# A graph network on one core: where the node batches stand among the edge passes, and how the edge tiles' r and z gates are multiplied

## The chip, the cores and the metric

One core of one Trainium2 chip runs the whole program; the other cores are idle. The metric is the device time in microseconds (us) of one execution, all four layers together. The kernel before was run three times: 5075.84, 5076.3 and 5077.25 us, so the median is 5076.3 us.

## The reference, cut to what matters

A graph of 100,000 nodes with 64 features each and 25,000 edges, sorted by destination. Four layers follow one another, each added to its input (the residual) and layer-normalised:

```python
x = _layernorm(x + attention_layer(x, edge_attr_16, src, dst))    # L0: softmax over each destination's edges
x = _layernorm(x + three_sage_layers(x, src, dst))                # L1: mean of sources, two products, norm, relu
x = _layernorm(x + two_gru_rounds(x, edge_attr_4, src, dst))      # L2: summed messages, a GRU cell, twice
x = _layernorm(x + mlp_messages(x, edge_attr_32, src, dst))       # L3: mean of MLP messages, one product
```

The part that the change touches in arithmetic is the GRU cell of L2, with `a` the summed messages and `h` the state:

```python
r = sigmoid(a @ W_ih[r] + b_ih[r] + h @ W_hh[r] + b_hh[r])
z = sigmoid(a @ W_ih[z] + b_ih[z] + h @ W_hh[z] + b_hh[z])
n = tanh(a @ W_ih[n] + b_ih[n] + r * (h @ W_hh[n] + b_hh[n]))
h = (1 - z) * n + z * h
```

All values are 32-bit floats. A node without an incoming edge receives no message, so its value is a function of its own features alone.

## The kernel before, in words

**Two kinds of work.** For every node the kernel computes the whole chain of layers as if no edge arrived ("node" work): 98 node tiles of 1024 nodes, taken in 49 batches of two. For the destinations of edges it computes the real thing ("edge" work): 25 edge tiles (TE = 25) of 1024 edges, in nine passes, and the last pass scatters its result over the rows that the node work wrote. A tile is 128 partitions by 512 columns: two strands of edges, one on partitions 0 to 63 and one on 64 to 127 (the 64 features), so weights are block-diagonal 128 by 128 matrices. A tile product is one 128x512 product, which the trace shows as two MATMUL records.

**The passes** (`PHASES`, lines 65 to 81) are src, d0 (attention), d1, d2, d3 (sage layers), d4, d5 (GRU rounds), d6a and d6b. Pass d(k+1) gathers, for each edge, the state of its source from the table in memory that pass d(k) wrote, so a pass can't gather before the last tile of the pass before it is stored: POOL waits in `table_ready` for the stores, then gathers tile after tile with eight indirect transfers each (`gather_tile`, line 1635; `last_gather`, line 1694, for d6a), four row buffers ahead at most. Before d1, POOL also waits for `src_slot`, the list of source rows, which DVE computes at lines 1207 to 1212, behind all of its d0 work. d6b has no node work: its 25 tiles of scatters are issued by POOL.

**Order of the work.** Every engine runs the same hand-written order (`take_turns`, `each_step`). The edge tiles of a pass go in pairs; a pair is a generator of "rounds" (10 in src, 9 in d0, 3 in d1 and d2, 4 in d3 and d4, 5 in d5, 3 in d6a), and a node batch is one of 9 rounds (norm 0, three sage layers, norm 4, two gates rounds, norm 5, row product). Within a step the last round of a pair or batch is issued together with the first of the next, and the node rounds are spread evenly between the edge rounds. `STEP` says how many groups of four tiles and how many node batches a step has: (1, 2) in src and d0, (2, 1) in d1 to d5 and d6a. Twenty-four tiles go in such steps; the last tile is a step of its own, with `last_batches` node batches beside it, one in src to d5 and none in d6a. That is 13 batches in src, 13 in d0, 4 in each of d1 to d5 and 3 in d6a. An engine takes its rounds strictly in this order, so nothing of the next pass is issued on PE, ACT or DVE before the batch of the last step has been issued.

**SP** (`each_step_of_sp`) issues the loads and stores: the edge tiles' loads two tiles ahead, the next node batch's rows as soon as the one before has been turned in (`next_nodes`), and a node batch's output once its row norm is done (`store_nodes`).

**A gates round of an edge tile pair** (`gates` with `msg` set, lines 508 to 520 on PE, 723 to 730 on ACT, 1033 to 1060 on DVE): on PE, for each of the two tiles, r into bank PA from the state and from the message (two tile products), then the same for z into bank PB, so eight products at L492; then for each tile the state's part of n into PA (L516, after r's sigmoid has read the bank) and the message's part of n into PB (L519, after z's sigmoid). ACT makes two sigmoids per tile (L726, L728) and a tanh (L730). The node batches' gates have no message part and keep their form.

**Weights** are loaded at the start by many small transfers, every other one on SP (L1361) and on ACT; the first PE instruction waits for all of them.

The lines that matter are these:

```python
STEP = {"src": (1, 2), "d0": (1, 2), "d1": (2, 1), ..., "d5": (2, 1), "d6a": (2, 1), "d6b": (1, 0)}
last_batches = lambda ph: min(STEP[ph][1], 0 if ph == "d6a" else 1)
```

## Time and profile before

| What | us |
|---|---|
| median of three runs | 5076.3 (5075.84 to 5077.25) |
| the profiled execution's own time | 5064.72 |
| its span in the profile | 5062.9 |
| PE busy | 3992.9 (79% of the span) |
| DVE busy | 3144.8 (62%) |
| ACT busy | 2668.3 (53%) |
| POOL busy | 2488.1 (49%) |
| PE's share of the chain that ended last | 56%, then issue 13%, DVE 11%, POOL 9%, ACT 8% |

The times of the kernel's runs and the profiled execution are not the same execution: the profiled one took 11.6 us less than the median. PE is the TensorE matmul engine, PEld its weight loads, DVE VectorE, ACT ScalarE, POOL GpSimd and SP SyncE. The granted clock is the share of TensorE's full clock that it was given in a stretch. A line of a window has its start and end, its length, the busy time and (in brackets) the instructions of PE, PEld, DVE, ACT and POOL, then the granted clock, the DMA engines' share and GB/s. A line of a timeline has start, duration, engine, line, operation, output and inputs, and in square brackets the idle time before it and what ended it. Busy time of a pipelined matmul engine includes the fill of the pipeline, so a busy PE isn't necessarily at its peak.

### The profile page before, as it was taken

Reading aid. Unit: us, or ns where it says so; the run is one execution under the profiler, and the core shown is the slowest. Engines: PE = TensorE matmul, PEld = TensorE weight load, DVE = VectorE, ACT = ScalarE, POOL = GpSimd, SP = SyncE. Lnnn points to the kernel's source line nnn. Section 1 sums busy time; section 2 is a strip of 40 time slices with the busy share of each in tenths; the row PEclk is TensorE's granted clock in tenths of the full one; section 3 lists DMA queues with packets and bytes.
Section 4 is the critical chain, followed back from the end, with each engine's and each line's share of the span. In section 5 each row is a group of like instructions: output and inputs, shape, how many; then the busy total and the mean of one; then the engine's idle time right before and its main releaser. Section 6 shows DMA issues by size and latency. Waiting matters only on the chain.

```text
span 5062.9 us, 54139 instructions
## 1 busy us (share of the span) xinstructions
PE 3992.9 (79%) x11433; PEld 1896.2 (37%) x11433; DVE 3144.8 (62%) x4618; ACT 2668.3 (53%) x3962; POOL 2488.1 (49%) x2768
## 2 busy tenths in 40 slices
PE   4888888898777877776988879978887788788631
PEld 2434434443333333333434434434443334344431
DVE  3766766666777777765767767755565555555431
ACT  2666666666566665663545556644444444455300
POOL 5243243334777666306746746444414343177376
PEclk9999999999999989998999999999999899899865
DMA  4211111111222323218956635433323333144431
GB/s 57 49 58 47 52 56 46 56 46 42 73 73 67 78 53 77 72 33 112 159 100 160 156 103 157 146 82 91 103 80 87 81 104 95 51 108 110 133 103 43
DMA packets 615025, 430.46 MB, mean 85 GB/s; under 512 B 429039, under 2 KB 431769, under 8 KB 614839
## 3 DMA queue, kind: packets, MB, share of 16 engines
q1 hardware_dynamic: 462409, 360.73, 24.0%
q0 software_dynamic: 76800, 64.99, 8.0%
q10 hardware_dynamic: 75650, 3.08, 1.6%
q14 instruction: 129, 1.06, 0.1%
q8 instruction: 37, 0.61, 0.0%
HBM read 252.17 MB, written 180.01 MB: 85 GB/s over the span
## 4 chain that ended last, share of the span: by engine, by line
PE 56%; issue 13%; DVE 11%; POOL 9%; ACT 8%; SPq 1%; DMA 1%; ACTq 0%; POOLq 0%; DVEq 0%
PE PA L492 22%; PE PB L483 13%; PE PB L492 7%; POOL rows L1635 5%; PE PA L516 4%; POOL out L1707 3%; PE PA L462 2%; DVE R L1038 2%; PE PA L469 1%; PE PB L477 1%; ACT R L719 1%; ACT L710 1%; ACT R L721 1%; DVE Z L987 1%; ACT R L730 1%
## 5 line engine op out<-in xcount | busy, mean ns | idle before, releaser
L1635 POOL DMA_INDIRECT rows<-table,gi x1000 | 980.0, 980 | 383.0 <-issue 280.7
L483 PE MATMUL PB<-R,mean_block 128*128 128x512 f32 x1726 | 896.7, 635 | 128.4 <-ACT R L719 112.7
L719 ACT ACTIVATE R<-PA,bcent 128x512 f32<-128x512 f32 x863 | 582.1, 687 | 683.8 <-PE PA L492 668.1
L721 ACT ACTIVATE R<-PB,eps 128x512 f32<-128x512 f32 x863 | 593.2, 687 | 331.5 <-PE PB L483 331.5
L1635 POOL DMA_INDIRECT rows<-in_x,gi x600 | 596.4, 994 | 212.6 <-issue 170.7
L987 DVE SCALAR_TENSOR_TENSOR X<-PA,bcent,R 128x512 f32<-128x512 f32 x419 | 312.4, 750 | 561.4 <-ACT R L721 550.5
L492 PE MATMUL PA<-Y,wcentred 128*128 128x512 f32 x888 | 480.1, 642 | 116.3 <-DVE Y L1030 104.0
L483 PEld LDWEIGHTS PB<-R,mean_block 128*128 128x128 f32 x1726 | 291.3, 196 | 720.5 <-issue 544.6
L1038 DVE SCALAR_TENSOR_TENSOR R<-PA,bias,R 128x512 f32<-128x512 f32 x296 | 220.9, 750 | 498.3 <-PE PA L516 291.2
L987 DVE SCALAR_TENSOR_TENSOR Z<-PA,bcent,R 128x512 f32<-128x512 f32 x444 | 331.1, 746 | 286.4 <-ACT R L721 285.8
L1587 POOL COPY gi<-src_slot 128x8 int32 (+1 forms) x125 | 28.9, 232 | 803.3 <-PE PA L469 342.8
L492 PE MATMUL PA<-X,centre 128*128 128x512 f32 x592 | 326.5, 653 | 96.7 <-ACT X L770 96.7
L730 ACT ACTIVATE R<-R,bias 128x512 f32<-128x512 f32 x296 | 212.9, 722 | 232.1 <-DVE R L1038 127.6
L710 ACT ACT_TABLE_LOAD x246 | 315.6, 1283 | 4.4
L462 PE MATMUL PA<-wcentred,X 128*128 128x128 f32 x984 | 169.2, 315 | 172.0 <-DVE AG L1300 167.7
L492 PE MATMUL PB<-X,wraw 128*128 128x512 f32 x592 | 288.1, 603 | 5.1 <-ACT R L721 1.6
L492 PEld LDWEIGHTS PA<-Y,wcentred 128*128 128x128 f32 x888 | 167.1, 202 | 333.0 <-issue 266.6
L1019 DVE TENSOR_SCALAR Z<-Z,bias 128x512 f32<-128x512 f32 x444 | 253.3, 571 | 37.3
L726 ACT ACTIVATE R<-PA,gate_b 128x512 f32<-128x512 f32 x296 | 198.4, 685 | 147.6 <-PE PA L492 145.6
L492 PE MATMUL PA<-Y,wraw 128*128 128x512 f32 x296 | 183.8, 746 | 108.9 <-DVE Y L1055 89.8
L1707 POOL DMA_INDIRECT out<-rows_o,gv x200 | 207.8, 1039 | 106.3 <-issue 55.0
L728 ACT ACTIVATE Z<-PB,gate_b 128x512 f32<-128x512 f32 x296 | 200.3, 688 | 95.5 <-PE PB L492 95.3
(248 smaller groups left out, 7025.1 us busy)
## 6 DMA issues: line engine op xcount, KB each, us to landing
SAME<-same_d SPq DMA_DIRECT2D x175, 256.5 KB
table<-rows_o SPq DMA_DIRECT2D x150, 256.0 KB
table<-rows_o SPq DMA_DIRECT2D x300, 128.0 KB
X<-state SPq DMA_DIRECT2D x150, 256.0 KB
DEG<-inv_degree_d SPq DMA_DIRECT2D x100, 256.0 KB
rows<-in_x SPq DMA_DIRECT2D x98, 256.0 KB, 4.0
out<-rows_o SPq DMA_DIRECT2D x98, 256.0 KB, 2.8
state<-X SPq DMA_DIRECT2D x75, 256.0 KB
```

Source lines behind the costliest of these rows:

```text
L462: last = mm(PA[b][:, q * P:(q + 1) * P], tokens, w, start=(k == 0), stop=(k == len(pairs) - 1))
L483: mm(PB[b][:, :], mean_block[:, :], R[b][:, :], start=True, stop=True)\
L492: last = mm(bank[b][:, :], w, st[b][:, :], start=(k == 0), stop=(k == len(pairs) - 1))
L710: nc.scalar.preload_act_table_set(which)
L719: lambda b: fn(R[b][:, :], PA[b][:, :], ACT.Square, bias=bcent[:, c:c + 1]))
L721: lambda b: fn(R[b][:, :], PB[b][:, :], ACT.Abs_reciprocal_sqrt, bias=eps[:, :]))
L730: lambda b: fn(R[b][:, :], R[b][:, :], ACT.Tanh, bias=bcol[f"ih_n{r}"]))
L987: v.scalar_tensor_tensor(dst[b][:, :], PA[b][:, :], bcent[:, c:c + 1], R[b][:, :], ALU.add, ALU.mult)\
L1019: v.tensor_scalar(Z[b][:, :], Z[b][:, :], bcol[f"g{i}"], bcol[f"be{i}"], ALU.mult, ALU.add)\
L1038: v.scalar_tensor_tensor(R[b][:, :], PA[b][:, :], bcol[f"hh_n{r}"], R[b][:, :], ALU.add, ALU.mult)\
L1635: g.indirect_dma_start(to[b][:, c * D:c * D + D], None, from_, column_of(gi[b], 8 * k + j))\
L1707: g.indirect_dma_start(out, column_of(gv[b], j), rows_o[b][:, c * D:c * D + D], None, bounds_check=N - 1, oob_is_err=False).then_inc(scatt ...
```

## The change

It does three things. The last step (the single 25th tile) of d0 to d5 gets no node batch: `last_batches` is 1 for src alone. The batches taken out go into d5 and d6a, whose steps become four tiles and one batch instead of eight tiles and one batch, so that d5 and d6a have six batches each (13, 12, 3, 3, 3, 3, 6, 6, again 49). And the r and z gates of the edge tiles are multiplied strand by strand: weights `ih_rz` and `hh_rz` hold r's and z's columns side by side, a product takes the 64 rows of one strand and yields r and z of that strand in one bank, strand 0 in PA and strand 1 in PB. ACT takes four sigmoids of 64 partitions instead of two of 128, and DVE waits for one stage more. The loads of the weights change with it.

```diff
--- before.py
+++ after.py
@@ -57,6 +57,8 @@
     gru = lambda r: [f"{s}{r}" for s in ("gate_r", "gate_z", "gate_n", "sig_r", "sig_z", "reset", "tanh",
                                          "diff", "scaled", "hidden")]
     src_row = ["row_product", "row_squared", "row_variance", "row_rstd", "row_normed"]
+    gru_in = lambda r: [f"{s}{r}" for s in ("gates_rz", "gate_n", "sig_low", "sig_r", "sig_z", "reset", "tanh",
+                                            "diff", "scaled", "hidden")]
     by_row = ["row_product", "row_centred", "row_squared", "row_variance", "row_rstd", "row_normed"]
     save = lambda l: [f"turned_out{l}", f"rows_out{l}"]
     chain = (["turned_in", "x_in"] + norm(0) + sage(0) + sage(1) + sage(2) + norm(4) + gru(0) + gru(1)
@@ -71,9 +73,9 @@
         ("d1", TE, ["turned_in", "mean"] + sage(0) + save(2)),
         ("d2", TE, ["turned_in", "mean"] + sage(1) + save(3)),
         ("d3", TE, ["turned_in", "mean"] + sage(2) + norm(4) + save(4)),
-        ("d4", TE, ["turned_in", "turned_edge", "times_degree", "message", "message_in", "reset_sum"] + gru(0)
+        ("d4", TE, ["turned_in", "turned_edge", "times_degree", "message", "message_in", "reset_sum"] + gru_in(0)
          + save(5)),
-        ("d5", TE, ["turned_in", "turned_edge", "times_degree", "message", "message_in", "reset_sum"] + gru(1)
+        ("d5", TE, ["turned_in", "turned_edge", "times_degree", "message", "message_in", "reset_sum"] + gru_in(1)
          + ["summed"] + norm(5) + save(6)),
         ("d6a", TE, ["turned_in", "src_in", "turned_edge", "edge_in", "end_state", "hidden_mm", "hidden_relu0",
                      "hidden_relu1", "message", "message_in"]),
@@ -81,9 +83,9 @@
     ]
 
 
-    STEP = {"src": (1, 2), "d0": (1, 2), "d1": (2, 1), "d2": (2, 1), "d3": (2, 1), "d4": (2, 1), "d5": (2, 1),
-            "d6a": (2, 1), "d6b": (1, 0)}
-    last_batches = lambda ph: min(STEP[ph][1], 0 if ph == "d6a" else 1)
+    STEP = {"src": (1, 2), "d0": (1, 2), "d1": (2, 1), "d2": (2, 1), "d3": (2, 1), "d4": (2, 1), "d5": (1, 1),
+            "d6a": (1, 1), "d6b": (1, 0)}
+    last_batches = lambda ph: 1 if ph == "src" else 0
     NODES = {ph: f"nodes_{ph}" for ph, (_, batches) in STEP.items() if batches}
     node_batch, n = {}, 0
     for ph, node_ph in NODES.items():
@@ -207,7 +209,7 @@
 
         NT = 10
         names = (["wr0", "wr1", "wr2", "wfc", "wl0", "wl1", "wl2", "wn", "w1x", "w1e", "w2", "wres"]
-                 + [f"{n}{t}" for t in range(2) for n in ("msg_s", "msg_d", "msg_e", "ih_r", "ih_z", "ih_n",
+                 + [f"{n}{t}" for t in range(2) for n in ("msg_s", "msg_d", "msg_e", "ih_rz", "ih_n", "hh_rz",
                                                           "hh_r", "hh_z", "hh_n")])
         wraw = sb("wraw", [P, len(names), P])
         wat = {n: wraw[:, i, :] for i, n in enumerate(names)}
@@ -271,8 +273,11 @@
             load_block(f"msg_s{t}", m[0:2 * D, :].rearrange("(n k) f -> k n f", n=2))
             load_block(f"msg_e{t}", one(m[2 * D:, :]))
             load_block(f"msg_e{t}", one(a["L2_gnn_b_msg"][t:t + 1, :]), 4)
-            load_block(f"ih_r{t}", a["L2_gnn_W_ih"][t].rearrange("k (n f) -> k n f", n=3))
+            load_block(f"ih_n{t}", one(a["L2_gnn_W_ih"][t][:, 2 * D:]))
             load_block(f"hh_r{t}", a["L2_gnn_W_hh"][t].rearrange("k (n f) -> k n f", n=3))
+            for name, w in (("ih", a["L2_gnn_W_ih"][t]), ("hh", a["L2_gnn_W_hh"][t])):
+                for h in range(H):
+                    weight_loads.append((wraw[h * D:h * D + D, names.index(f"{name}_rz{t}"), :], w[:, 0:2 * D]))
         w3 = a["L3_gnn_W1"]
         for h in range(H):
             weight_loads += [(w3s[h * D:h * D + D, :], w3[0:D, :]), (w3d[h * D:h * D + D, :], w3[D:2 * D, :]),
@@ -506,13 +511,21 @@
                     product(ph, t, bs, PB, [(wat["wres"], X)], "residual_mm", ["rstd1"])
 
             def gates(ph, t, bs, r, st, waits, msg):
-                m = lambda g: [(wat[f"ih_{g}{r}"], MSG)] if msg else []
-                more = ["message_in"] if msg else []
-                product(ph, t, bs, PA, [(wat[f"hh_r{r}"], st)] + m("r"), f"gate_r{r}", waits + more)
-                product(ph, t, bs, PB, [(wat[f"hh_z{r}"], st)] + m("z"), f"gate_z{r}", [])
-
-                for b in bs:
-                    wait(pe, ph, f"sig_r{r}", t, b)
+                if msg:
+                    for b in bs:
+                        for w in waits + ["message_in"]:
+                            wait(pe, ph, w, t, b)
+                        for k, (w, x) in enumerate(((wat[f"hh_rz{r}"], st), (wat[f"ih_rz{r}"], MSG))):
+                            for h, bank in enumerate((PA, PB)):
+                                half = slice(h * D, h * D + D)
+                                last = mm(bank[b][:, :], w[half, :], x[b][half, :], start=(k == 0), stop=(k == 1))
+                        last.then_inc(sem_of(ph, "gates_rz"), per(ph))
+                else:
+                    product(ph, t, bs, PA, [(wat[f"hh_r{r}"], st)], f"gate_r{r}", waits)
+                    product(ph, t, bs, PB, [(wat[f"hh_z{r}"], st)], f"gate_z{r}", [])
+
+                for b in bs:
+                    wait(pe, ph, f"sig_low{r}" if msg else f"sig_r{r}", t, b)
                     last = mm(PA[b][:, :], wat[f"hh_n{r}"], st[b][:, :], start=True, stop=True)
                     if msg:
                         wait(pe, ph, f"sig_z{r}", t, b)
@@ -722,10 +735,23 @@
 
             def gates(ph, t, bs, r, msg):
                 need_tables(GATES)
-                per_tile(ph, t, bs, f"sig_r{r}", [f"gate_r{r}"],
-                         lambda b: fn(R[b][:, :], PA[b][:, :], ACT.Sigmoid, bias=gate_b[:, 2 * r:2 * r + 1]))
-                per_tile(ph, t, bs, f"sig_z{r}", [f"gate_z{r}"],
-                         lambda b: fn(Z[b][:, :], PB[b][:, :], ACT.Sigmoid, bias=gate_b[:, 2 * r + 1:2 * r + 2]))
+                def sigmoid(b, gate, h, bank):
+
+                    from_ = slice(gate * D, gate * D + D)
+                    return fn((R, Z)[gate][b][h * D:h * D + D, :], bank[b][from_, :], ACT.Sigmoid,
+                              bias=gate_b[from_, 2 * r + gate:2 * r + gate + 1])
+                if msg:
+                    for b in bs:
+                        wait(act, ph, f"gates_rz{r}", t, b)
+                        sigmoid(b, 0, 0, PA)
+                        sigmoid(b, 1, 0, PA).then_inc(sem_of(ph, "sig_low"), per(ph))
+                        sigmoid(b, 0, 1, PB).then_inc(sem_of(ph, "sig_r"), per(ph))
+                        sigmoid(b, 1, 1, PB).then_inc(sem_of(ph, "sig_z"), per(ph))
+                else:
+                    per_tile(ph, t, bs, f"sig_r{r}", [f"gate_r{r}"],
+                             lambda b: fn(R[b][:, :], PA[b][:, :], ACT.Sigmoid, bias=gate_b[:, 2 * r:2 * r + 1]))
+                    per_tile(ph, t, bs, f"sig_z{r}", [f"gate_z{r}"],
+                             lambda b: fn(Z[b][:, :], PB[b][:, :], ACT.Sigmoid, bias=gate_b[:, 2 * r + 1:2 * r + 2]))
                 per_tile(ph, t, bs, f"tanh{r}", ["reset_sum" if msg else f"reset{r}"],
                          lambda b: fn(R[b][:, :], R[b][:, :], ACT.Tanh, bias=bcol[f"ih_n{r}"]))
 
@@ -1035,6 +1061,8 @@
                 tmp = Y if r == 0 else W
                 for b in bs:
                     wait(dve, ph, f"gate_n{r}", t, b)
+                    if msg:
+                        wait(dve, ph, f"sig_r{r}", t, b)
                     v.scalar_tensor_tensor(R[b][:, :], PA[b][:, :], bcol[f"hh_n{r}"], R[b][:, :], ALU.add, ALU.mult)\
                         .then_inc(sem_of(ph, "reset"), per(ph))
                     if msg:
@@ -1388,7 +1416,7 @@
 
                 ready()
                 load(0, range(0, 2))
-                if stores_before is not None:
+                if stores_before is not None and last_batches(stores_before):
                     store_nodes(stores_before, (TE - 1, 0))
                 fours, batches = STEP[ph]
 
@@ -1409,7 +1437,7 @@
                         store_nodes(ph, (t, batches - 1))
                 if peel:
                     step(0)
-                if batches and not last_batches(ph):
+                if ph == "d6a":
                     for t in range(0, TE - 1 - fours * B, fours * B):
                         step(t)
                 else:
```

## Rows read from the trace of the kernel before

**Rows 1.** Windows of the whole steps: src, d0, d2, d3, d4, d5, d6a.
```profile
163.10:1095.00 931.90, 820.26 (x2401) 383.12 (x2402) 626.56 (x961) 607.56 (x930) 347.59 (x401) 0.96 0.17 51
1269.10:2216.50 947.40, 748.35 (x1969) 331.36 (x1970) 699.75 (x1027) 587.38 (x866) 571.52 (x634) 0.91 0.26 66
2669.80:2919.70 249.90, 218.19 (x650) 103.40 (x649) 190.97 (x270) 138.84 (x207) 171.92 (x189) 0.95 0.63 161
2993.60:3283.30 289.70, 272.60 (x793) 125.02 (x792) 209.36 (x295) 179.40 (x260) 171.51 (x189) 1.00 0.51 154
3360.00:3786.30 426.30, 364.64 (x1033) 188.22 (x1034) 248.72 (x338) 192.56 (x268) 167.72 (x189) 0.92 0.34 91
3867.10:4369.80 502.70, 408.31 (x1130) 189.84 (x1129) 281.93 (x391) 232.15 (x326) 167.83 (x189) 0.93 0.33 90
4447.70:4726.40 278.70, 246.30 (x890) 116.42 (x889) 144.49 (x201) 161.80 (x255) 188.09 (x197) 0.99 0.40 107
```
**Rows 2.** Windows, last tile of d1 to d5 up to the next pass.
```profile
2590.20:2669.80 79.60, 57.45 (x123) 22.98 (x122) 37.94 (x59) 33.55 (x48) 32.26 (x36) 0.83 0.25 63
2919.70:2993.60 73.90, 50.64 (x120) 20.37 (x119) 37.49 (x57) 33.44 (x48) 31.92 (x36) 0.91 0.26 74
3283.30:3360.00 76.70, 51.33 (x127) 20.87 (x125) 41.06 (x68) 37.12 (x56) 32.64 (x36) 0.92 0.25 67
3786.30:3867.10 80.80, 60.99 (x136) 25.82 (x135) 39.62 (x62) 38.02 (x55) 32.44 (x36) 0.84 0.26 69
4369.80:4447.70 77.90, 57.13 (x140) 23.84 (x139) 40.83 (x64) 39.05 (x56) 26.97 (x29) 0.91 0.22 58
```
**Rows 3.** Timeline of POOL: each pass's first gather (and d1's last).
```profile
2297.77 0.19 POOL L1587 COPY gi<-src_slot 128x8 int32 x1 [202.71 <-DVE src_slot L1212]
...
2562.36 0.46 POOL L1587 COPY gi<-src_slot 128x8 int32<-128x8 int32 x1
...
2615.32 0.19 POOL L1587 COPY gi<-src_slot 128x8 int32 x1 [41.38 <-DMA table<-rows_o]
...
2941.56 0.19 POOL L1587 COPY gi<-src_slot 128x8 int32 x1 [34.17 <-DMA table<-rows_o]
...
3312.93 0.19 POOL L1587 COPY gi<-src_slot 128x8 int32 x1 [63.76 <-DMA table<-rows_o]
...
3822.41 0.19 POOL L1587 COPY gi<-src_slot 128x8 int32 x1 [94.81 <-DMA table<-rows_o]
...
4411.07 0.19 POOL L1689 COPY gi<-src_slot 128x8 int32 x1 [120.79 <-DMA table<-rows_o]
```
**Rows 4.** Timeline of DVE at the end of d0.
```profile
2296.90 0.37 DVE L1212 SCALAR_TENSOR_TENSOR src_slot<-src_map,idf 128x200 int32<-128x200 int32 x1
```
**Rows 5.** Timeline of PE: the node batch in d3's last step.
```profile
3283.74 1.04 PE L469 MATMUL PB<-ident,rows 128*128 128x128 f32 x8
...
3347.32 3.75 PE L492 MATMUL PA<-Y,centre 128*128 128x512 f32 x4 [5.67 <-DVE Y L1060]
...
3353.91 2.05 PE L462 MATMUL PA<-wcentred,X 128*128 128x128 f32 x16 [0.82 <-DVE X L987]
```
**Rows 6.** Timeline of PE: first 64-row product of a d6a pair, what follows.
```profile
4501.12 1.12 PE L674 MATMUL PA<-XS,w3s 64*128 64x512 f32 x2
...
4507.43 1.12 PE L492 MATMUL PA<-X,wraw 128*128 128x512 f32 x2
```
**Rows 7.** Timeline of PE and ACT: a d5 pair's gates.
```profile
4051.78 1.02 PE L492 MATMUL PA<-Y,wraw 128*128 128x512 f32 x2
4062.08 1.88 PE L492 MATMUL PA<-X,wcentred 128*128 128x512 f32 x4
...
4053.89 0.69 ACT L726 ACTIVATE R<-PA,gate_b 128x512 f32<-128x512 f32 x1
```
**Rows 8.** Timeline of PE: a message product behind DVE.
```profile
4167.20 2.07 PE L492 MATMUL PA<-AG,wraw 128*128 128x512 f32 x2 [9.09 <-DVE EF L1097]
```
**Rows 9.** Timeline of SP: a weight load.
```profile
42.70 0.59 SPq L1361 DMA_DIRECT2D w3o<-in_L_gnn_W  x1
```

## The prediction

> **What bounds the kernel now.** I read the windows of whole steps first, then those from the last tile of a pass to the next pass, then the timelines of POOL, PE and ACT at the places in question. The windows show no engine full in the whole: PE is busy 88% of src's time, 79% of d0's, 94% of d3's, 86% of d4's, 81% of d5's and 88% of d6a's [rows 1]. What repeats is a chain. A node batch has nine rounds that wait for one another, and the next batch starts when the last has ended. Its PE work is 2 tiles x 20 products x 0.86 us (twelve products in 10.30 us, [rows 7]) = 34.4, plus 1.0 to turn the tiles in and 2.05 for the row product [rows 5]: 37.5 us. Yet with one edge tile beside it, it lasts from 3283.74 to 3355.96, 72.2 us [rows 5]. So about half of a batch is waiting, and a pass that gives it other work to fill the holes gets it cheaply. In d0 a batch goes with two edge tiles: 947.4 / 12 = 79.0 us; in src 931.9 / 10 = 93.2 us. In d6a one goes with eight light edge tiles: 278.7 / 3 = 92.9 us; in d5 with eight heavy ones: 502.7 / 3 = 167.6 us; in d4 426.3 / 3 = 142.1 us; in d3 289.7 / 3 = 96.6 us [rows 1].
>
> The seams: from the last tile's start to the next pass's first pair on PE go 79.6, 73.9, 76.7, 80.8 and 77.9 us after d1 to d5 [rows 2]. Meanwhile POOL's first gather stands at 25.1, 21.9, 29.6, 36.1 and 41.3 us after the start of that stretch [rows 2, 3]. It is thus the node batch that PE is held by, not the gather. After d0 the gather itself waits for DVE's `src_slot` at 2296.90, which stands behind the node batch; d0's last tile began at 2216.5, so the first gather comes 81.3 us later [rows 1, 3, 4].
>
> **The change, part by part.** I sum from first gather to first gather. A pass that starts without a lead needs two gathered tiles before its first pair. A tile costs POOL (2562.36 - 2297.77) / 24 = 11.0 us in d1 [rows 3]; with some 2 us for the landing, 24 us.
>
> *Start.* Eight more weight transfers, four on SP at 0.59 us and a gap [rows 9]; PE waits for the last of them: +2.6.
>
> *After d0.* The edge tile alone: 6.0 us of products (seven), 15 of DVE (four scans and the small steps that the last tile adds), 9 of ACT with two table loads, 2.5 of turning, some 2.5 of hand-overs, 3.5 for the store: 38 us against 81.3 (an estimate that adds the instructions of that stretch of the timeline). -43; bounds -35 and -50.
>
> *d1 and d2.* Both follow POOL's 11 us a tile, and d1 already starts without a lead, so only its tail shrinks: turn-in, one scan, one layer, turn-out and store are 17 us against 25.1: -8. d2 loses the lead of 43 us that four full buffers gave it: from first gather to last tile 304.4 now (2615.32 to 2919.7). Then 24 x 11.2, and about the 27.8 us that d1 takes from its last gather to its last tile (2562.36 to 2590.2): 296. -8, and its tail -5: -13.
>
> *d3.* PE sets the pace, 96.6 a step. 24 + 289.7 = 314 against 341.7 (2941.56 to 3283.3): -28; tail 21 against 29.6: -8. Together -36.
>
> *Gates.* A d5 pair's eight r and z products cost 8 x 0.86 = 6.9 us of PE without a hole, and the pair's message and gates run 15.5 us back to back. In d6a twelve 64-row products, six for each of a pair's tiles, last from 4501.12 to 4507.43, 6.31 us, instead of 10.3: the two strands run at the same time, and 1.1 us is lost in starting and ending [rows 6]. Eight would take 4.5. The last of the sigmoids then decides: a table load of 1.3 us first, and 8 x 0.65 us for eight sigmoids (they run at 0.69 alone [rows 7], a little less in a row; whether 64 partitions cost less isn't shown, so they are put at the full price; the floor is half). The last z is read 7.4 us after the gates began and the last product ends at 8.5, against 10.3: -1.8 a pair; bounds -3 and, if ACT is late, +1.5. DVE's new wait, for r's second half, comes before the message part's product has ended and holds nothing. The Trainium skill speaks against this part: "TensorEngine Tiling (Array Packing)", section PSUM Bottleneck, says that tiling speeds up TensorE but not the evacuation of PSUM. By that rule the pair gains nothing, since ACT reads as many columns again, and the sum would be some 40 us higher; it is a rival below.
>
> *d4.* 24 + 426.3 - 12 pairs x 1.8 = 429 against 473.4 (3312.93 to 3786.3): -44; tail 28 against 36.1: -8. Together -52.
>
> *d5.* Six steps of four tiles and a batch. PE work of an edge tile: eleven products and three turnings, 10.8 us, less 1.2: 9.6; four and a batch are 76 us. That is src's load (a pair there 40, a batch 37.5), and src keeps PE at 83% of such work in 93.2 us. One round of edge and one of nodes alternate as there. In today's d5 the pairs with two light node rounds go fast, and the one behind both gates rounds left PE idle for 9.09 us, because the pair's scans stood behind the node's gates on DVE [rows 8]; such meetings come in every second pair now. I take 91 us: bounds 84 and 99. From first gather to last tile 24 + 6 x 91 = 570 against 547.3 (3822.41 to 4369.7): +23; tail -9. Together +14.
>
> *d6a.* Six steps of four tiles and a batch. Here the moved batches lose their cover: eight light tiles took 92.9 us with one batch, and most of that was time the gather needs anyway (8 x 11). With four tiles the gather takes 45, PE's work is 37.5 + 4 x 4.4 = 55, and the batch's own chain is what is left: 72.2 with one edge tile and partly at half clock, 79.0 in d0 with two heavier ones. I take 76: bounds 69 and 82. 26 + 6 x 76 = 482 against 315.3 (4411.07 to 4726.4): +167. SP's new order puts the loads of a step's second pair behind the batch's store; they are needed some 35 us later, so it is put at nothing.
>
> *Cold starts.* PE is now idle at six seams for 25 to 35 us. The row shows what that does: after 5.67 us of idleness four records took 3.75 us where such four take 1.88 [rows 5, 7], the lower of the clock's two levels, 1.2 instead of 2.4 GHz. I charge 2 us a seam: +12. The Trainium skill ("TensorE: Matmul & The Clock Gate", section The HAM clock gate) has half rate as the default that activity lifts; by it every seam pays, as charged.
>
> Sum: 2.6 - 43 - 8 - 13 - 36 - 52 + 14 + 167 + 12 = +44. On the profiled execution's 5064.7 that is 5109; the median of the runs lies 11.6 higher, so 5120. The batches count 49 as before. d6b waits for the same last tile and is unchanged.
>
> **The rivals.**
> *Faster.* The chain of a batch shrinks where edge work is light and PE warm: d5 84, d6a 69 a step. Then 12 x 7 = 84 less: -40, 5036. For it: part of the 72.2 ran at half clock. Against it: d0 takes 79.0 with two tiles at a granted clock of 0.91. The place of decision is one sum: a d5 step and a d6a step together last 167 in my forecast, and the change breaks even at 160.
> *Slower still.* Node gates and edge gates meet in each d5 pair and DVE's queue holds PE as in the row of the 9.09 us [rows 8]; d5 98, d6a 81: +116, 5192.
> *The gates gain nothing or lose* (by ACT, the page's rule): 12 pairs in d4 and in d5; the gain of 1.8 turns into 0 to +1.5, so 43 to 79 us more: 5163 to 5199.
> *The seams don't close.* The first pair's loads and gathers, no longer early, land late (8 us a seam): +48, 5168.
>
> **How the numbers follow.** The forecast 0.44, the faster rival 0.20, slower still 0.14, the gates 0.10, the seams 0.06, and 0.06 for lying near zero between forecast and faster rival. A measurement of this kernel can tell about 0.2%, 10 us, from no change. Slower by more: 0.68; the same: 0.08; faster: 0.24. The range 5050 to 5190 leaves out the lower part of the faster rival and the worst of the others.
>
> **What would show it.** After the change: first gather of d1 near 2258 (2297.77 before), `src_slot` right behind d0's last norm; seams of 42 to 65 us with a clock of 0.5 at their end; d2's gathers without the stall for buffers; d6a's six steps at 76 and d5's at 91; 64x512 products at L492's place in pairs of overlapping records; 64-partition sigmoids of 0.6 to 0.7. The forecast is wrong if a d5 and a d6a step together stay under 160 us, or if the seams stay above 70.

## The result, and the profile after

The kernel after takes 5162.5 us (median of four runs, 5157.2 to 5169.4), the one before 5076.1 in the same series (5067.2 to 5077.3): a ratio of 1.0175, 95% interval 1.0163 to 1.0187. It is 86 us slower, where I had forecast 44 us slower (5120, range 5050 to 5190). The profiled executions stand at 5160.5 and 5064.7, 95.8 us apart; the account below is made between these two.

Windows of the kernel after: whole steps of d3 and d4, the second to sixth step of d5 and of d6a, then the five seams from a pass's last tile to the next pass's first pair on PE.

```profile
2907.00:3206.50 299.50, 276.24 (x793) 127.02 (x794) 206.44 (x290) 177.81 (x256) 194.15 (x214) 0.98 0.47 143
3247.00:3666.10 419.10, 338.85 (x1033) 165.74 (x1034) 248.14 (x337) 225.10 (x316) 190.04 (x214) 0.90 0.34 90
3811.60:4293.00 481.40, 413.82 (x1205) 180.63 (x1204) 315.57 (x451) 290.57 (x420) 137.50 (x153) 0.96 0.30 84
4434.30:4820.70 386.40, 316.25 (x986) 141.04 (x985) 199.88 (x285) 207.52 (x316) 145.20 (x153) 0.95 0.23 65
...
2557.20:2595.40 38.20, 7.23 (x18) 2.72 (x17) 8.10 (x14) 5.12 (x8) 9.85 (x12) 0.67 0.49 142
2872.50:2907.00 34.50, 7.61 (x17) 2.80 (x15) 7.52 (x13) 5.11 (x8) 9.55 (x12) 0.57 0.56 181
3206.50:3247.00 40.50, 12.36 (x22) 4.22 (x20) 8.33 (x18) 7.00 (x12) 9.32 (x12) 0.61 0.46 131
3666.10:3710.30 44.20, 12.99 (x32) 5.23 (x30) 10.87 (x18) 8.71 (x14) 10.62 (x13) 0.62 0.51 147
4293.00:4343.10 50.10, 23.09 (x53) 9.09 (x51) 17.51 (x29) 15.66 (x22) 9.55 (x11) 0.68 0.37 104
```

The seams, 74 to 81 us before [rows 2], are 35 to 50 now, at a granted clock of 0.57 to 0.68: that part works. The price stands in the third and fourth row: a d5 step takes 481.4 / 5 = 96.3 us with PE busy 82.8, and a d6a step, with only four light tiles, 386.4 / 5 = 77.3 with PE busy 63.3.

POOL's first gather of each pass in the kernel after, to be read against [rows 3]:

```profile
2263.01 0.19 POOL L1615 COPY gi<-src_slot 128x8 int32 x1 [167.84 <-DMA table<-rows_o]
...
2580.14 0.19 POOL L1615 COPY gi<-src_slot 128x8 int32 x1 [40.67 <-DMA table<-rows_o]
...
2893.38 0.19 POOL L1615 COPY gi<-src_slot 128x8 int32 x1 [32.53 <-DMA table<-rows_o]
...
3233.63 0.19 POOL L1615 COPY gi<-src_slot 128x8 int32 x1 [60.05 <-DMA table<-rows_o]
...
3695.30 0.19 POOL L1615 COPY gi<-src_slot 128x8 int32 x1 [84.08 <-DMA table<-rows_o]
...
4329.80 0.19 POOL L1717 COPY gi<-src_slot 128x8 int32 x1 [120.02 <-DMA table<-rows_o]
```

The first no longer waits for DVE's `src_slot` but for a store, and it comes 34.8 us earlier. The distance between neighbours is a pass with its tail. With the last tiles' starts (2216.8, 2590.2, 2919.7, 3283.3, 3786.3, 4369.8, 4726.4 before; 2217.0, 2557.2, 2872.5, 3206.5, 3666.1, 4293.0, 4820.7 after) it gives the account:

| part | before | after | difference | forecast |
|---|---|---|---|---|
| up to d0's last tile | 2216.8 | 2217.0 | +0.2 | +2.6 |
| d0's tail | 81.0 | 46.0 | -35.0 | -43 |
| d1 and its tail | 317.5 | 317.1 | -0.4 | -8 |
| d2 and its tail | 326.2 | 313.2 | -13.0 | -13 |
| d3 and its tail | 371.4 | 340.3 | -31.1 | -36 |
| d4 and its tail | 509.5 | 461.7 | -47.8 | -52 |
| d5 and its tail | 588.7 | 634.5 | +45.8 | +14 |
| d6a | 315.3 | 490.9 | +175.6 | +167 |
| after d6a's last tile | 336.5 | 338.0 | +1.5 | 0 |
| cold starts | | (in the rows above) | | +12 |

Timelines of DVE, SP and ACT at the end of d0 in the kernel after:

```profile
2249.96 0.37 DVE L1240 SCALAR_TENSOR_TENSOR src_slot<-src_map,idf 128x200 int32<-128x200 int32 x1
```
```profile
2251.08 1.22 SPq L1464 DMA_DIRECT2D table<-rows_o  x2
```
```profile
2250.39 0.60 ACT L776 ACTIVATE rows_o<-PB 128x512 f32<-128x512 f32 x1 [2.00 <-PE PB L482]
2250.40 0.73 ACTq L786 DMA_DIRECT2D attr_back<-in_edge_attr  x1
```

The edge tile's chain ends as forecast: `src_slot` stands at 2249.96 and the store is issued at 2251.08, 34 us behind the tile's start. But POOL sees the store landed only at 2263.0, 12 us on; I had 3.5. Just before the store, ACT issues a reading-back of edge attributes, 12,200 rows of 16 bytes each.

The gates, on PE (a pair's r and z products and the start of its n products) and on ACT (its first and last sigmoid):

```profile
3929.16 0.69 PE L521 MATMUL PA<-Y,wraw 64*128 64x512 f32 x1
3929.17 0.69 PE L521 MATMUL PB<-Y,wraw 64*128 64x512 f32 x1
...
3932.27 0.59 PE L521 MATMUL PA<-MSG,wraw 64*128 64x512 f32 x1
3932.28 0.59 PE L521 MATMUL PB<-MSG,wraw 64*128 64x512 f32 x1
3932.80 1.12 PE L529 MATMUL PA<-Y,wraw 128*128 128x512 f32 x2
...
3936.86 1.12 PE L532 MATMUL PB<-MSG,wraw 128*128 128x512 f32 x2 [0.29 <-ACT Z L741]
```
```profile
3931.20 0.68 ACT L741 ACTIVATE R<-PA,gate_b 64x512 f32<-64x512 f32 x1 [1.91 <-PE PB L521]
...
3936.12 0.68 ACT L741 ACTIVATE Z<-PB,gate_b 64x512 f32<-64x512 f32 x1
```

The records come in twins, 0.01 us apart: the two strands' products run at the same time, eight in 3932.80 - 3929.16 = 3.6 us, where eight full products took 6.9 (eight of the twelve in 10.3 us, [rows 7]). ACT pays for it: a sigmoid of 64 partitions takes 0.68 us, no less than the 0.69 of 128 [rows 7], so its eight follow one another until 3936.80, and the last n product starts only then, after a wait of 0.29 us. ACT thus decides when the round ends. The whole round, up to the next product on PE at 3937.82, is 8.7 us instead of 10.3.

### The profile page after: what moved, and what is told of

It is laid out like the page before. It is cut to its first block, busy times and chain, and to the rows that moved or that the text cites. A ratio compares the mean times of both kernels' runs of the same rounds, so it can differ in the third digit from the quotient of the medians.

```text
span 5158.7 us, 54807 instructions
## 1 busy us (share of the span) xinstructions
PE 3942.2 (76%) x11433; PEld 1853.8 (36%) x11433; DVE 3143.2 (61%) x4618; ACT 2726.1 (53%) x4056; POOL 2487.2 (48%) x2768
## 4 chain that ended last, share of the span: by engine, by line
PE 24%; POOL 10%; issue 9%; DVE 6%; ACT 6%; DMA 1%; POOLq 0%; DVEq 0%; SPq 0%; ACTq 0%
PE PA L497 9%; POOL rows L1663 7%; PE PB L488 5%; POOL out L1735 3%; PE PB L497 2%; ACT Z L741 1%; ACT R L741 1%; PE PA L529 1%; PE PA L474 1%; PE PB L482 1%; PE PA L521 1%; DVE R L1066 1%; PE PA L467 1%; DMA rows<-table,gi 1%; ACT L723 1%
## 5 line engine op out<-in xcount | busy, mean ns | idle before, releaser
L1663 POOL DMA_INDIRECT rows<-table,gi x1000 | 974.2, 974 | 383.0 <-issue 280.6
L474 PE MATMUL PA<-ident,rows 128*128 128x128 f32 x800 | 135.3, 311 | 239.8 <-DMA rows<-table,gi 220.7
L497 PE MATMUL PB<-X,wraw 128*128 128x512 f32 x542 | 262.2, 604 | 5.6 <-ACT R L734 1.9
L1722 POOL DMA_INDIRECT rows<-table,gi x200 | 206.2, 1031 | 75.7 <-issue 55.5
```

The lines of the kernel that those rows point to most:

```text
L497: last = mm(bank[b][:, :], w, st[b][:, :], start=(k == 0), stop=(k == len(pairs) - 1))
L1663: g.indirect_dma_start(to[b][:, c * D:c * D + D], None, from_, column_of(gi[b], 8 * k + j))\
```

## The experiments

### Gates and batches apart

`gates_only`: the kernel after, with the batches of before.

```diff
-"d5": (1, 1), "d6a": (1, 1)
+"d5": (2, 1), "d6a": (2, 1)
-last_batches = lambda ph: 1 if ph == "src" else 0
+last_batches = lambda ph: int(ph in ('src', 'd0', 'd1', 'd2', 'd3', 'd4', 'd5'))
```

> The kernel before with the 64-row r and z products alone; the batches stand where they stood. Theory: the part pays, about 1.2 us a pair as d4's pairs showed in the changed kernel, 24 pairs, and a few us at the two tails: 5035 to 5050 us. Rival (eight sigmoids make ACT the bound, and the overshoot of the forecast is theirs): 5076 or more.

Measured: 5040.6 us (5037.6 to 5043.4), ratio to before 0.9926 (0.991 to 0.9943).

`old_gates`: the kernel after with its batches, and the r and z gates as before.

```diff
-for k, (w, x) in enumerate(((wat[f"hh_rz{r}"], st), (wat[f"ih_rz{r}"], MSG))):
...
+product(ph, t, bs, PA, [(wat[f"hh_r{r}"], st)] + m("r"), f"gate_r{r}", waits + more)
+product(ph, t, bs, PB, [(wat[f"hh_z{r}"], st)] + m("z"), f"gate_z{r}", [])
```

> The changed kernel with the old r and z products; the batches alone are moved. Theory: slower than the changed kernel by what the gates give, 25 to 40 us: 5185 to 5205 us, so that the moved batches alone cost some 115 us. Rival (the gates cost): 5162 or less.

Measured: 5193.9 us (5181.6 to 5195.7), ratio 1.0221 (1.0202 to 1.024). So one half of the change gains and the other loses far more. The gates gain in d4 (473.3 to 458.1 us from first gather to last tile) and d5 (547.3 to 530.2): 32 us for 24 pairs, 1.3 a pair, where I forecast 1.8. As a whole they give 24 us between the two profiled executions, 39 between the medians, and 31 on top of the moved batches (old_gates against the kernel after). The moved batches cost 119.7 us by the spans of the kernel after and of gates_only (5158.7 and 5039.0).

### What a batch costs where

`three_to_d6a`: the last steps of d0, d3 and d4 give their batches to d6a, d5 stays as before.

```diff
-"d5": (1, 1), "d6a": (1, 1)
+"d5": (2, 1), "d6a": (1, 1)
-last_batches = lambda ph: 1 if ph == "src" else 0
+last_batches = lambda ph: int(ph in ("src", "d1", "d2", "d5"))
```

> Three batches (from the last steps of d0, d3 and d4) stand in d6a, all else as before, with the new gates. Theory (each batch has a floor of its own, and d6a's cover is used up): d6a's 24 tiles take 470 us instead of 279, the three seams give back 35, 31 and 30, the gates 30: 5110 to 5140 us. Rival (the loss comes from the seams and from d5, not from d6a): 5040 or less.

Measured: 5141.9 us (5137.1 to 5142.3), ratio 1.0123 (1.0106 to 1.014), at the upper end of what was expected.

`two_to_d5`: the last steps of d0, d3 and d5 give theirs to d5's whole steps, d6a stays as before.

```diff
-"d5": (1, 1), "d6a": (1, 1)
+"d5": (1, 1), "d6a": (2, 1)
-last_batches = lambda ph: 1 if ph == "src" else 0
+last_batches = lambda ph: int(ph in ("src", "d1", "d2", "d4"))
```

> Three batches leave the last steps of d0, d3 and d5, and d5's steps hold six in all instead of three; all else as before, with the new gates. Theory: d5's 24 tiles cost 45 to 50 us more, the seams of d0 and d3 give back 35 and 31, d4's gates 14: 5035 to 5055 us, level with the gates alone. Rival (what makes the change slow is d5): over 5080.

Measured: 5054.2 us (5052.1 to 5056.8), ratio 0.9954 (0.9937 to 0.9971). All four kernels have the new gates, so against gates_only each shows what a batch costs in a place. A seam here is the tail of one pass and the next pass up to its last tile:

| batch taken from the last step of | seam with it (gates_only) | without | gain | without it in |
|---|---|---|---|---|
| d0 | 376.6 | 340.2 | 36.4 | after |
| d1 | 330.2 | 315.3 | 14.9 | after |
| d2 | 367.2 | 334.0 | 33.2 | after |
| d3 | 487.7 | 459.6 | 28.1 | after |
| d4 | 567.2 | 536.4 | 30.8 | three_to_d6a |
| d5 | 356.8 | 341.8 | 15.0 | two_to_d5 |

| three more batches in | three | six | price of one |
|---|---|---|---|
| d5 (two_to_d5) | 530.2 | 624.3 | 31.4 |
| d6a (three_to_d6a) | 314.8 | 507.9 | 64.4 |

The six seams give 158.4 us. (A seam whose batches stay differs by up to 3 us between these kernels, so each gain is good to about that.) In the kernel after itself, d5's three cost 59.7 + 30.8 = 90.5 (the tail of d4 and d5, 626.9 against 567.2, with d4's gain taken out), d6a's three 170.9 + 15.0 = 185.9. 90.5 + 185.9 - 158.4 = 118.0, of the 119.7 to be explained. So a moved batch costs 31 us in d5, about what the better seams give (28 to 36; d1 and d5 give only 15), and twice that in d6a. There the loss is.

### Why the first batches of a pass are cheap and the next ones dear

`edges_alone`: the kernel after with d5 and d6a without any batch; the twelve batches are left out. It ran once, 4830.9 us.

```diff
-"d5": (1, 1), "d6a": (1, 1)
+"d5": (2, 0), "d6a": (2, 0)
```

> The kernel after without the twelve node batches beside d5 and d6a (their 24 node tiles are not computed; 37 batches remain). It gives the floor of both passes. Theory: an edge pass costs nothing but its own pace, and a batch beside it costs only what that pace doesn't hide: d6a from first gather to last tile falls from 491 to about 290 us (24 tiles at the gather's 11 us and some 25 of start), d5 from 598 to 300 to 350, so that three batches in d6a (315 before) had cost some 8 us each and the three moved there some 58 each, in d5 alike. Rival (each batch costs its whole chain wherever it stands): d6a near 315 - 3 x 59 = 140, which the gather would have to allow, or at least well under 260.

Windows of d5 and of d6a up to the last tile: edges_alone from the second pair on (11 pairs, 22 tiles), then gates_only from the first.

```profile
3764.90:4178.80 413.90, 279.56 (x753) 119.87 (x754) 171.13 (x222) 163.64 (x223) 151.54 (x175) 0.78 0.35 95
4251.50:4496.00 244.50, 159.64 (x529) 84.11 (x529) 41.50 (x42) 66.70 (x110) 175.93 (x194) 0.76 0.39 103
```
```profile
3860.30:4345.30 485.00, 380.47 (x1126) 166.49 (x1125) 281.48 (x391) 263.94 (x374) 168.49 (x189) 0.93 0.34 93
4423.80:4702.10 278.30, 245.90 (x887) 116.02 (x886) 144.16 (x201) 161.49 (x255) 188.34 (x195) 0.99 0.39 107
```

From first gather to last tile d6a alone takes 284.9 us, as expected: 244.5 / 22 = 11.1 us a tile is the pace of POOL's gathers, 11.0 [rows 3]. What a batch costs is read between kernels whose seam before the pass is alike, here without a batch in it:

| from first gather to last tile | no batch (edges_alone) | three | six (after) | price of one of the first three | of the next three |
|---|---|---|---|---|---|
| d5 | 475.0 | 507.2 (three_to_d6a) | 597.7 | 10.7 | 30.2 |
| d6a | 284.9 | 306.0 (two_to_d5) | 490.9 | 7.0 | 61.6 |

The rival, the whole chain for each batch, is out for the first three; in d6a the next three come near it. My number for d5 was far off: I expected 300 to 350, it takes 475.0. A heavy pair alone lasts 413.9 / 11 = 37.6 us with PE busy 25.4 of them at a granted clock of 0.78. In gates_only the fastest pairs, which have light node rounds beside them, take 33.5, with more work on PE and a clock of 1.00:

```profile
3901.40:3934.90 33.50, 27.58 (x86) 11.64 (x86) 22.89 (x32) 19.87 (x29) 15.89 (x18) 1.00 0.40 110
```

So d5's edge work has large holes, three batches fit into them, and the next three find less.

`light_d5`: the kernel after with two of the three message products of d5's edge tiles left out. It ran once, 5120.2 us.

```diff
-product(ph, t, bs, PA, [(wat[f"msg_s{r}"], AG), (wat[f"msg_d{r}"], W), (wat[f"msg_e{r}"], EF)],
-        "message", ["times_degree"])
+product(ph, t, bs, PA, [(wat[f"msg_s{r}"], AG)] + ([] if r == 1 else [(wat[f"msg_d{r}"], W),
+                        (wat[f"msg_e{r}"], EF)]), "message", ["times_degree"])
```

> The kernel after with two of the three message products of d5's edge tiles left out (the destination's and the attributes' part), 8 of a step's products less at 0.86 us each: 6.9 us of PE a step. Theory (a d5 step is PE's work with holes of a fixed share, 82.8 of 96.3 us busy, and my forecast counted 6.8 us too little of that work): the step falls by 6 to 8 us, to 88.5 to 90, and d5 from 598 to 551 to 562. Rival (the step is the chain of hand-overs, with the node gates meeting the edge gates): it falls by under 3 us, d5 stays above 580.

The same five steps of d5 in light_d5:

```profile
3809.20:4256.30 447.10, 379.51 (x1123) 165.29 (x1122) 315.48 (x451) 290.58 (x420) 138.97 (x153) 0.96 0.33 91
```

447.1 / 5 = 89.4 us a step, 6.9 less than 96.3, with PE's busy time 6.9 less (413.82 - 379.51 = 34.3, over 5). d5 falls from 597.7 to 556.6. Every microsecond of work taken out shortens the step by one, and the 13.5 us of holes stay as they are (67.6 us in five steps in both). They stay wait by wait. PE's two largest waits in these five steps (us in total, times, longest), in the kernel after and then in light_d5:

```profile
PE PB L488 <- ACT R L732: 29.4, 14, 2.8
PE PA L497 <- DVE EF L1125: 13.5, 9, 2.3
```
```profile
PE PB L488 <- ACT R L732: 29.4, 14, 2.8
PE PA L497 <- DVE EF L1125: 13.5, 9, 2.3
```

The theory holds, and the rival of hand-overs falls: the wait that it is built on, the one for DVE's `EF`, is 2.7 us a step and never above 2.3 at a time, where [rows 8] has 9.09.

`light_d6a`: the kernel after with two of d6a's three hidden products per strand left out. It ran once, 5140.7 us.

```diff
-mm(bank[b][:, :], w3s[r, :], XS[b][r, :], start=True, stop=False)
-mm(bank[b][:, :], w3d[r, :], Y[b][r, :], start=False, stop=False)
-last = mm(bank[b][:, :], w3e[r, :], EF[b][r, :], start=False, stop=True)
+last = mm(bank[b][:, :], w3e[r, :], EF[b][r, :], start=True, stop=True)
```

> The kernel after with two of the three hidden products per strand of d6a's edge tiles left out (the source's and the destination's part), so 4.2 us less of PE per pair and 8.4 per step. Theory (a step of four tiles and one batch is the batch's own chain): the step of 78.5 us falls by at most 2, to 76.5 or more, and d6a from 491 to 478 or more. Rival (PE's work sets the step): it falls by the full 8.4 to 70, d6a to 440.

```profile
4437.70:4803.40 365.70, 279.18 (x825) 115.27 (x824) 200.25 (x285) 208.53 (x315) 147.90 (x153) 0.93 0.25 69
```

365.7 / 5 = 73.1 us a step, 4.2 less than 77.3, for 7.4 us less of busy PE. Neither theory is right: a bit over half of the work comes back as time. The pairs tell where: the first of a step, 28.8 us, falls to 25.5; the second, with most of the node rounds, stays at 49.7. In the first, work decides. In the second, PE's longest wait is 5.6 us in both kernels, for DVE's sum at the end of the node batch's gates (L1088 in the kernel after), so the batch's chain is there unchanged; that it alone holds the pair was not tested.

### The seam behind d0

`early_turn`: both readings-back of edge attributes are issued ahead of d0, not behind d0 and d1.

```diff
+turn_back(4)
+turn_back(32)
 each_step(act, "d0", d0, nodes_of("d0"), fresh=fresh)
...
-for i, w in ((0, 4), (1, 32), (2, None)):
-    if w:
-        turn_back(w)
+for i in range(3):
```

> The kernel after, with ACT's two readings-back of turned edge attributes issued ahead of d0 instead of at the seam behind it. Theory: at that seam d0's table store waits behind these transfers, so it lands 5 us earlier, ACT's queue is free sooner, and the first gather of d1 comes 5 to 12 us sooner (34 to 41 us behind the start of d0's last tile, 46.0 now); the whole is 5150 to 5158. Rival: the store's landing takes 12 us by itself, nothing changes (46 us, 5160 to 5165), or the transfers now disturb d0's start and it is up to 5 us slower.

Measured: 5311.4 us (5305.9 to 5315.6), ratio 1.0473. ACT's timeline at the start of d0:

```profile
1267.40 0.73 ACTq L786 DMA_DIRECT2D attr_back<-in_edge_attr  x1
1267.56 0.28 ACT L769 ACTIVATE V<-V,eps 128x8 f32<-128x8 f32 x1
1268.16 170.17 ACTq L786 DMA_DIRECT2D attr_back<-in_edge_attr  x1
1438.52 0.60 ACT L830 ACTIVATE XS<-PA 128x512 f32<-128x512 f32 x1 [170.68 <-issue]
```

The first transfer is issued in 0.73 us; the second occupies ACT's queue for 170.17, and ACT does nothing in that time. In the kernel after, where this second transfer is issued by itself behind d1, it takes 0.67. What I had expected at the seam did come: d1's first gather stands 37.5 us behind d0's last tile, 46.0 before, so the store had been held up by the reading-back beside it.

`early_four`: only the 4-wide one is issued ahead of d0.

```diff
+turn_back(4)
 each_step(act, "d0", d0, nodes_of("d0"), fresh=fresh)
...
-for i, w in ((0, 4), (1, 32), (2, None)):
+for i, w in ((0, None), (1, 32), (2, None)):
```

> The kernel after, with only the first of the two readings-back (the 4-wide attributes, 12,192 rows of 16 bytes) issued ahead of d0; the 32-wide one stays where it was. What is to be told apart is why early_turn cost 150 us: there ACT's second issue took 170 us at d0's start. Theory (the queue takes one such reading-back at once and holds ACT at the next until the first has drained): with one alone ACT isn't held, and only the gain of the seam is left, d1's first gather 37 to 39 us behind d0's last tile (46.0 in after), 5148 to 5155 in all. Rival (any such transfer beside d0's loads holds ACT or the loads): 5165 or more.

Measured (the rows are 12,200, not 12,192): 5167.4 us (5163.0 to 5168.7), ratio 1.0175 (1.0158 to 1.0192), the same as the kernel after. The time is the rival's, its mechanism isn't: ACT is not held. With 0.72 for the first transfer alone and 0.67 for the second alone, the hold needs the one right behind the other (the second alone ahead of d0 was not run). The seam is again 37.5 us. But the gain of 8.5 us is given back at d0's start: d0's last tile begins 12 us later (2229.0), d0's first step taking 91.0 us where it took 82. The transfer costs some 10 us beside d0's start or at its end alike.

`edge_first`: gates_only, with the last step's node rounds spread at half rate in every pass, so that the edge tile ends in the first half of the batch, and the source slots computed before the batch's end.

```diff
-stretch = n_edge if last else n_node
+stretch = n_edge / 2 if last else n_node
...
 norm_of(ph, t, bs, 0, X)
+if is_seam(t):
+    source_slots()
```

> The batches of the kernel before with the new gates (5040.6 measured), but in the last step of d0 to d5 the edge tile's rounds stand two to each node round, so that the edge tile ends in the first half of the batch, and the source slots are computed by DVE in d0's last edge round instead of behind the batch. Theory (the batch covers the seam if the edge tile doesn't wait for it): d1's first gather falls from 81 to 45 to 55 us behind the last tile, d1 gains 25 to 35 us, the other tails fall by 5 to 15 us without gain in d3 to d6a, where PE is held by the batch; in all 5000 to 5020. Rival: the batch's own chain ends as late as before and d1 waits for it, 5030 to 5042.

Measured: 5071.0 us (5063.5 to 5078.7), ratio 0.9997 (0.9987 to 1.0008): 30 us worse than gates_only, and 50 above what I expected. Behind d0 it gains what I expected (tail and d1 350.4 us against 376.6) and at d1's seam 4.2, but up to d0's last tile it loses 25.6, as src's last step is spread in the same way and takes 112 us instead of 81, and the seams of d2, d3, d4 and d5 lose 5.8, 11.0, 3.4 and 17.6. There the gather was ready anyway and the batch held PE [rows 2]; that an edge tile which ends earlier only leaves the batch's second half with nothing beside it is my reading, not tested. `combined`, the same with both readings-back ahead of d0, repeats early_turn's loss, with ACT's queue held for 163.8 us:

> The last kernel with the readings-back issued ahead of d0 as well. Theory: 2 to 8 us below it. Rival: equal to it within 2 us, since the batch beside the last tile holds PE longer than the store takes.

5234.5 us (5223.0 to 5235.9), ratio 1.0321.

`d0_first` keeps this order for d0 alone, and `slots_only` keeps the source slots alone, with the order as before.

```diff
-stretch = n_edge if last else n_node
+stretch = n_edge / (2 if ph == "d0" else 1) if last else n_node
```

> edge_first cut down to the one seam where it shortened anything: the batches of before, the new gates, the last step's node rounds spread at half rate in d0 alone, and the source slots computed in d0's last edge round. From edge_first, whose d0 tail and d1 together took 350.4 us against 376.6 with the gates alone, while its other seams lost 50 us: 26 us less than the gates alone, 5010 to 5020. Rival (what d0 gains is paid back at d1's end, as its gathers no longer have a lead): 5030 to 5040.

> d0_first without its order: the batches of before and the new gates, the last step's rounds spread as before, and only the source slots computed by DVE in d0's last edge round. It tells which of d0_first's two edits gave its 30 us. Theory (both are needed: the slots must not stand behind the batch, and the edge tile must end early in it): d1's first gather moves only as far as the edge tile's end allows, from 81 to 65 to 75 us behind the last tile, against 51 in d0_first, and the whole is 5025 to 5036. Rival (the slots were all): d1's first gather near 51 to 55 us, 5010 to 5018.

POOL's first gather of d1 in gates_only, slots_only and d0_first:

```profile
2297.37 0.19 POOL L1615 COPY gi<-src_slot 128x8 int32 x1 [201.63 <-DVE src_slot L1240]
```
```profile
2291.92 0.19 POOL L1618 COPY gi<-src_slot 128x8 int32 x1 [199.47 <-DMA table<-rows_o]
```
```profile
2268.09 0.19 POOL L1618 COPY gi<-src_slot 128x8 int32 x1 [171.48 <-DMA table<-rows_o]
```

d0_first: 5015.3 us (5010.3 to 5017.7), ratio 0.9879 (0.9862 to 0.9895). It beats both kernels and is the fastest of all that ran. The gather comes 50.8 us behind d0's last tile instead of 80.9. Against gates_only it gains 25 us by the medians and 30.5 by the spans of the profiled executions. With the slots alone (5034.4 us, ratio 0.9929, 0.9911 to 0.9946) it comes at 77.7, since the edge tile's store is late as well; I had expected 65 to 75. So the slots alone give nothing that the ratios can tell from gates_only (0.9929 and 0.9926; by the medians 6 us), and the order on top of them gives 19 us by the medians. The order without the slots was not run; the gather would then still have to wait for `src_slot`, which stands at the batch's end. In both kernels the gather follows the store's issue by 3.5 us; the reading-back is issued behind it there. `d0_first_early` adds early_four's edit:

> d0_first with the 4-wide reading-back issued ahead of d0. Theory: 0 to 8 us below d0_first, since the store at the seam then lands sooner. Rival: the node batch holds the seam, nothing is gained.

5020.1 us (5016.6 to 5026.8), ratio 0.9885 (0.9868 to 0.9901): no gain, as its rival had it, though for another reason. The gather stands at 50.8 us again, because here there was no reading-back beside the store to be taken away, and d0's 24 tiles take some 16 us longer, as in early_four they took 10.

## Why the prediction was half right

**The direction and its reason were right.** I put most of the loss into d6a, where the moved batches lose the cover of the gather, and the gains into the seams. Both are there. The point of decision, a d5 step and a d6a step together, forecast at 167 us with 160 as break-even, came to 96.3 + 77.3 = 173.6.

**The step that failed is the size of d5's step**: 91 us against 96.3, +14 forecast against +45.8 for d5 and its tail; 32 of the 52 us that the forecast missed (95.8 against 44). The failing sentence is "PE work of an edge tile: eleven products and three turnings, 10.8 us", so 9.6 with the new gates and 76 us a step. Two windows settle it. If b is a batch's busy PE and e a heavy tile's, gates_only gives 3b + 24e = 380.5 and the kernel after 5b + 20e = 413.8, so b = 38.7 and e = 11.0: 82.8 us of PE a step. light_d5 shows that it is work that counts there, one for one. And the row was in hand: d5's window of before has PE busy 408.31 us [rows 1], less three batches of 37.5 is 295.8, over 24 tiles 12.3, not 10.8; 11.1 with the new gates, and so 82 a step.

The waiting in a step, 15 us forecast and 13.5 measured, came out near partly by luck. The share of 83% that I took from src was itself made with the short count: 77.5 us of counted work in 93.2. Src's window has PE busy 820.26 / 10 = 82.0 of them [rows 1], 88%, and so 11.2 us of waiting. With windows on both sides the forecast would have been 82 + 11 = 93 us a step and some 5130 in all, better but still 3 us a step short.

**d6a** was right in kind: 76 forecast, 77.3 in the steady steps, 167 against 175.6. The same slip is in it, with less effect: 4.4 us of PE a light tile, where [rows 1] give (246.30 - 112.5) / 24 = 5.6, so 55 us of PE a step against 63.3 measured. light_d6a shows why it mattered less: only some half of the work is time there. The 76 itself was chosen between 72.2 and 79.0 and not worked out, so that it came this near is in part luck.

**The seams** gave less than forecast: d0's 35.0 instead of 43, d1's 0.4 instead of 8, d3's and d4's 4 to 5 us less each, together 25 us less than forecast with the 12 for cold starts not counted, so 13 net. Of d0's 8 us the store's landing explains all: 12 us against 3.5, and early_turn and early_four take 8.5 off by moving the reading-back. Where none stands beside the store, as in d0_first, the 3.5 are right. In d1 I forecast no cost in the pass itself; it took 1.8 us more, and its tail shrank by 2.2, not 8. The tails I had added up without their small steps came out 4 to 6 us too short in d1, d2, d3 and d5. The seams' windows have a granted clock of only 0.57 to 0.68, which may be part of it; where each of these went was not tested.

**Cold starts** were charged at 12 us, and the passes' first pairs show no such cost. In the kernel after PE's first pair of d3 takes 35.9 us where later first pairs of a step take 26.7, but the difference is the wait for the second gathered tile. PE's rows at the start of d3:

```profile
2906.98 1.11 PE L474 MATMUL PA<-ident,rows 128*128 128x128 f32 x4 [17.75 <-DMA rows<-table,gi]
2916.30 1.11 PE L474 MATMUL PA<-ident,rows 128*128 128x128 f32 x4 [8.21 <-DMA rows<-table,gi]
...
2919.11 3.19 PE L497 MATMUL PA<-X,centre 128*128 128x512 f32 x4
```

From the second tile at 2916.3 to the next pair at 2942.9 it is 26.6, though four records run in 3.19 us here where they take 1.96 in the next step. Counted so, the first pair takes 35.3 against 38.0 in d4, 44.9 against 46.1 in d5 and 29.9 against 28.8 in d6a. The waiting for that tile was in the forecast already (24 us for two gathered tiles; 22.9 in d3), so the 12 us stand for nothing that a run shows in the passes, and they hid half of the 25 us by which the seams gave less. The half rate itself is plain where PE has waited for ACT within d5, four records in 3.54 us instead of 1.95:

```profile
3942.40 3.54 PE L488 MATMUL PB<-R,mean_block 128*128 128x512 f32 x4 [2.70 <-ACT R L732]
```

**The gates** paid 1.3 us a pair, forecast 1.8; the rival that they gain nothing is out, by gates_only and its interval. ACT decides the end of the round, as both the forecast and the rival had it: its eight sigmoids last 5.6 us (0.70 apart, where I had 0.65) against 3.6 of products. But n's products go beside them, so the round still gets shorter. The Trainium skill, "TensorEngine Tiling (Array Packing)", section PSUM Bottleneck, says that tiling doesn't speed up the evacuation of PSUM, and the trace agrees: eight sigmoids of 0.68 us for four of 0.69. What I drew from it, that the pair gains nothing, doesn't follow and didn't happen.

**The other rivals.** "Slower still" named 5192 by steps of 98 and 81. The total lies midway between forecast and it, and d5's 96.3 is nearer its 98 than my 91. But its mechanism, DVE's queue holding PE in d5, isn't there: the waits for DVE's `EF` are 2.7 us a step, and all holes together 13.5. "Faster" is out: the steps did not come near 84 and 69. "The seams don't close" is out too: the seams behind d1 to d5 are 35 to 50 us long, and the second gathered tile of d3 is turned in 22.9 us behind the first gather, where the forecast allowed 24. The start, forecast at +2.6, is +0.2.

## What to carry to other kernels

Work that fills holes is priced by the margin, not by its average: the first three batches in d6a cost 7 us each and the next three 62, because a pass has a pace of its own (here the gather) that hides just so much; before moving work, compute for each place what is left of its holes. Take the work of a tile from the busy time of a whole window and use a count of instructions only to explain it; where the two differ by 12%, as here, the window is right. A share of waiting must come from the same kind of number as the work that it is put on. And before a seam is emptied, look at what it waits for: behind d0 it was the order within the last step, and putting the edge tile ahead of the batch, with the source slots, gave 25 us without a price elsewhere, where most other seams, which waited for the batch itself, lost by the same edit.

## What the runs showed of the hardware

- A second transfer of many small rows, issued on ACT right behind one of 12,200 rows of 16 bytes, held ACT's queue for 170.17 us (163.8 in combined), against 0.73 for the first; the engine stood still. Either alone took 0.67 to 0.74 us to issue. But the first alone cost d0's start 9 us (91.0 against 82), or at the seam 8.5 us of a store's landing.
- An activation of 64 partitions by 512 columns takes as long as one of 128: 0.68 against 0.69 us. Two 64-row products into two banks start within 0.01 us of each other and run side by side.
- Edge pairs without a batch beside them are slower than with a light one: 37.6 us at a granted clock of 0.78 in d5, against 33.5 at 1.00 in gates_only. That the clock is the cause is likely, and was not tested by itself.
